# A routed expert kernel whose hidden block H is computed turned, with the gate's residual stationary and the router in nine parts

## The chip, the cores and the metric
One Trainium2 chip, eight cores, each of which runs the same program on its own 2048 rows. A core has a matrix engine (TensorE, PE in the rows; its weight loads are PEld), VectorE (DVE), ScalarE (ACT), GpSimd (POOL) and SyncE (SP, which only issues transfers here), each with an instruction stream of its own, in order, tied by semaphores. The metric is the device time of the slowest core in microseconds (us).

## The reference
```python
xn = _layernorm(x, axis=-1)
x = x + attn(xn, w_qkv, w_proj, b_proj) + ffn(xn, gate_weight, gate_bias, up, down, shared_up, shared_down)

# attn: per row n, softmax over the 16 heads g of q[h].k[g] * 64**-0.5, times v[g]; then a
#       swapaxes + reshape over the sequence, times w_proj.T, + b_proj
# ffn:
scores = sigmoid(x2d @ gate_weight.T)             # 8 experts
sfc = scores + gate_bias                          # 2 groups of 4: keep the group with the larger top-2 sum
topk_idx = top_k(masked sfc, 2);  topk_w = 2.5 * scores[topk_idx] / (sum + 1e-20)
h = einsum('th,eih->tei', x, up);  r2 = relu(h) ** 2
routed = einsum('tei,ehi,te->th', r2, down, cw)   # E=8, I=512, H=1024
shared = relu(x @ shared_up.T) ** 2 @ shared_down.T   # 2048 wide
```
x is (2, 8192, 1024) in float32.

## The kernel before, in words
Every operand is split into a bfloat16 high part and a bfloat16 low part (the rest), and a product is three matmuls: high x high, high x low, low x high. The helper `three` (lines 628 to 632) issues them, so most matmuls carry the lines 630, 631 and 632.

**The dense stream.** TensorE walks 512 half slots h (0 to 511), 128 for each of four chunks of 512 rows. `dense(h)` issues twelve matmuls of 512 columns with half of a weight slot: in each chunk first v (half slots 0 to 15), then q and k (16 to 47), shared up (48 to 79), shared down and the projection (80 to 127). After `dense(h)` TensorE does the side stages that `stages()` (line 53) lists at h. ACT and VectorE walk the same list: in each half slot first the EARLY stages (the splits W, WL, U, X, XL and the row stages), then the eviction of the dense results (ACT on odd half slots, VectorE on even ones, and v and the outputs at single ones), then the other side stages. The final sort puts HL, TR and TX first among those of a half slot. Nothing is scheduled at run time: the table is the order.

**The first chunk** also prepares: 64 weight slots are split (W on ACT, WL on VectorE) and written back, and the 16 tiles of router rows t (every five half slots) are normalised, split, transposed (RX, RY) and multiplied with the gate weights (G, at half slots 6 to 81). In G the 8 columns of gate weights are stationary and 128 rows move: 24 matmuls for a tile, into 8 partitions of PSUM tile `pr`. For every four tiles ACT copies them out (LA) and TensorE turns them back (LT). The router (`route`, on VectorE) is a chain of small steps, each waiting for the last; it ran in four parts at half slots 95, 98, 101 and 104, with TensorE's counting of tokens (in stage RT 3) at 104. Stages TO and TI turn slots into token lists, for the gathers on GpSimd (GX the rows, GU and GD the expert weights).

**The routed blocks.** 39 blocks q of 128 slots, one every 7 half slots; block q begins at b = 132 + 7q:
- TX (both halves) transposes the gathered rows into `xgt`, through PSUM tile `po`; ACT copies the first half out, VectorE the second.
- U: each block needs 16 units of expert weights of 128 x 512, which ACT casts to the high part (L1340) and VectorE subtracts to the low part (L1102), into a ring of five. Unit n's cast waits until TensorE has used unit n-5.
- H, in two halves: 24 matmuls of 512 columns into `pr`, the rows of xgt stationary, units 0 to 7 moving. The result is slots by hidden units.
- ACT then does relu, square and the cast to the high part (L1427, L1429, L1431); VectorE the low part (stage HL, L1223), into `rhl`.
- TR: eight transposes (L846) back into `pr`, which VectorE copies to `r2t` (L1230).
- Y, in two halves: `r2t` stationary, units 8 to 15 moving, 24 matmuls of 512 columns, into `po` and `pr`. YS stores them.
Before its first matmul Y waits for r2t and for ACT's copy (L1420) of the next block's first TX half, since both use `po`.

Of the kernel before, what the change touches and what calls it, by code (L numbers as in the profile page):

```python
# [52 lines left out]
def stages():  # L53
# [75 lines left out]
    for q in range(NQ):  # L129
        b = first + 7 * q  # L130
        for d, us in ((1, (5, 6, 7, 8)), (2, (9, 10)), (3, (11, 12)), (5, (13, 14, 15, 16)),
                      (6, (17, 18)), (7, (19, 20))):
            for u in us:
                n = 16 * q + u
                if n < 16 * NQ:
                    put(b + d, "U", n // 16, n % 16)
        put(b, "H", q, 0)
        put(b + 1, "H", q, 1)
        put(b + 2, "HL", q)
        if q + 1 < NQ:  # L140
            put(b + 2, "TX", q + 1, 0)
        put(b + 3, "TR", q)
# [15 lines left out]
    for stages_ in at:  # L158
        stages_.sort(key=lambda s: s[0] not in ("HL", "TR", "TX"))
# [3 lines left out]
def build_nc():  # L163
# [27 lines left out]
    with ExitStack() as _st:  # L191
# [39 lines left out]
        prb, pob = pr[:, :].bitcast(BF16), po[:, :].bitcast(BF16)  # L231
# [14 lines left out]
        rhl = RT[:, 2048:2560].bitcast(BF16)  # L246
# [3 lines left out]
        lgt = RT[0:8, 1024:1536]  # L250
# [12 lines left out]
        c_mask, c_id8, c_eps = cs[:, 92:124], cs[0:8, 124:132], cs[:, 132:133]  # L263
# [24 lines left out]
        pe_d, pe_g, pe_lt, pe_rt = sig("pe_d"), sig("pe_g"), sig("pe_lt"), sig("pe_rt")  # L288
        pe_s, pe_o, pe_b, pe_ti, a_b = sig("pe_s"), sig("pe_o"), sig("pe_b"), sig("pe_ti"), sig("a_b")
        v_oh, v_tid, a_mb = sig("v_oh"), sig("v_tid"), sig("a_mb")  # L290
        pe_tx, pe_tr, pe_xt, a_xt, v_xt = sig("pe_tx"), sig("pe_tr"), sig("pe_xt"), \
# [9 lines left out]
        v_hl, v_tx, v_tr, v_y, v_cc = sig("v_hl"), sig("v_tx"), sig("v_tr"), sig("v_y"), sig("v_cc")  # L301
        a_c, a_w, a_x, a_row = sig("a_c"), sig("a_w"), sig("a_x"), sig("a_row")
        a_la, a_rt, a_ln, a_rstd = sig("a_la"), sig("a_rt"), sig("a_ln"), sig("a_rstd")
# [323 lines left out]
        def tensor_prog(E):  # L627
# [84 lines left out]
            def stage(s):  # L712
# [35 lines left out]
                elif k == "G":  # L748
# [6 lines left out]
                    elif t % 4 == 0:  # L755
                        E.wait_ge(*v_lg.at(t // 4 - 1))
                    o = 128 * (t % 4)
                    for kc in range(8):
                        m = three(pr[0:8, o:o + 128], ghl[:, 8 * kc:8 * kc + 8],
                                  ghl[:, 64 + 8 * kc:72 + 8 * kc], hi[:, 128 * kc:128 * kc + 128],  # L760
                                  lo[:, 128 * kc:128 * kc + 128], kc == 0, kc == 7)
                    m.then_inc(*pe_g.up(t))
                elif k == "LT":
                    c = s[1]
                    E.wait_ge(*a_la.at(c))
                    for t in range(4):
# [3 lines left out]
                elif k == "RT" and s[1] == 3:  # L770
# [59 lines left out]
                elif k == "H":  # L830
# [48 lines left out]
        def vector_prog(E):  # L879
# [58 lines left out]
            def route(part):  # L938
# [5 lines left out]
                if part == 0:  # L944
# [15 lines left out]
                                         ALU.mult), "r", 5)  # L960
                    done(E.reduce_max(km, v3(a, 32), AX.X), "r", 6)
# [6 lines left out]
                elif part == 1:  # L968
# [9 lines left out]
                    src = sf  # L978
                    for k, oh in ((0, oh1), (1, oh2)):
                        m1, km = tmp(7, 16), tmp(7)[:, 16:32]  # L980
                        done(E.reduce_max(m1, v3(src), AX.X), "r", 20 + 10 * k)
                        done(E.tensor_tensor(v3(a), v3(src),
                                             m1.unsqueeze(2).broadcast_to([128, 16, 8]),
                                             ALU.is_equal), "r", 21 + 10 * k)
                        done(E.tensor_tensor(v3(a), v3(a),
                                             c_d8.unsqueeze(1).broadcast_to([128, 16, 8]),
                                             ALU.mult), "r", 22 + 10 * k)
                        done(E.reduce_max(km, v3(a), AX.X), "r", 23 + 10 * k)
# [597 lines left out]
```

## Time and profile before
| | |
|---|---|
| median of 3 runs | 2063.15 us (2058.83 to 2153.68) |
| the profiled execution's own time | 2062.33 us |
| its span, slowest core (core 2) | 2060.8 us |
| spans of the eight cores | 2035.5 to 2060.8 us |
| mean granted TensorE clock, core 2 | 0.983 |
| TensorE busy | 1937.4 us (94%) |
| VectorE busy | 1165.4 us (57%) |
| ScalarE busy | 934.6 us (45%) |
| GpSimd busy | 492.6 us (24%) |

A matmul's busy time is its own duration, and consecutive ones overlap: what counts for the stream is the distance from one start to the next. In a row of the timeline the first number is the start in us from the span's start, the second the time to the end of the group, and "x8" the number of instructions. A bracket gives the idle time of that engine before the row and what ended it. The granted clock is 1.00 at the upper of TensorE's two levels (2.4 GHz) and 0.50 at the lower (1.2 GHz). Lines are those of the kernel before.

### The profile page before, as it was taken

To read this page: it belongs to the slowest core of one execution; us is meant where nothing else is said; L and a number is where in the kernel's file an instruction comes from. 1 tells how busy PE (TensorE), PEld (TensorE's weight loads), DVE (VectorE), ACT (ScalarE), POOL (GpSimd) and SP (SyncE) were. 2 spreads that over 40 slices of the span, in tenths; PEclk is the share of its full clock that TensorE was granted. 3 is DMA by queue.
4 is the path that set the end of the run, shared out by engine and by line. 5 is a ranking of instruction groups with operands and counts; after the bars stand their busy time and mean duration, and the time that the engine had idled before them with its cause. 6 is when DMAs were issued, how large, how long until landed. Compare 5 with 4: busy or idle time off the path is not lost.

```text
span 2060.8 us, 34926 instructions; the slowest of 8 cores (2035.5 to 2060.8 us)
## 1 busy us (share of the span) xinstructions
PE 1937.4 (94%) x11291; PEld 927.4 (45%) x11291; DVE 1165.4 (57%) x2057; ACT 934.6 (45%) x1714; POOL 492.6 (24%) x547
## 2 busy tenths in 40 slices
PE   5999999799999989999999999998999999999999
PEld 2445444344444444444444444444444444444444
DVE  5666767762565665666544565565556445456630
ACT  3466764212555555544444555565344445334200
POOL 1111121112323322223323322222223322111100
PEclk9999999899999999999999999999999999999999
DMA  7778768666535324346455443433543335667662
GB/s 238 249 263 272 228 223 277 215 211 216 172 93 182 100 79 143 108 124 217 139 179 177 154 144 93 153 109 88 174 118 129 121 112 174 222 217 262 224 225 82
DMA packets 180888, 355.67 MB, mean 173 GB/s; under 512 B 81739, under 2 KB 82403, under 8 KB 180710
## 3 DMA queue, kind: packets, MB, share of 16 engines
q1 hardware_dynamic: 112310, 234.26, 36.4%
q0 software_dynamic: 68400, 119.17, 17.5%
q8 instruction: 95, 1.56, 0.3%
q14 instruction: 83, 0.68, 0.1%
HBM read 391.49 MB, written 91.76 MB: 235 GB/s over the span
## 4 chain that ended last, share of the span: by engine, by line
PE 69%; DVE 12%; issue 7%; ACT 7%; DMA 3%; SPq 1%; ACTq 0%; DVEq 0%; POOL 0%; another core or an unknown queue 0%; POOLq 0%
PE d L630 15%; PE d L632 15%; PE d L631 15%; PE pr L630 5%; PE pr L632 4%; PE pr L631 4%; ACT wu L1340 2%; DVE wu L1102 2%; DVE pc L1175 2%; PE po L630 2%; PE po L632 1%; PE po L631 1%; PE po L826 1%; PE ps L814 1%; DMA ew<-xa_rows 1%
## 5 line engine op out<-in xcount | busy, mean ns | idle before, releaser
L1102 DVE TENSOR_TENSOR wu<-ew,wu 128x512 bf16<-128x512 f32 x624 | 397.7, 687 | 464.5 <-ACT wu L1340 452.4
L600 POOL DMA_INDIRECT ew<-wexp,widx x312 | 343.7, 1102 | 782.3 <-DVE wu L1102 712.8
L630 PE MATMUL d<-xb,wr 128*128 128x512 bf16 x1024 | 391.8, 383 | 0.0
L632 PE MATMUL d<-xb,wr 128*128 128x512 bf16 x1024 | 390.9, 382 | 0.0
L631 PE MATMUL d<-xb,wr 128*128 128x512 bf16 x1024 | 390.9, 382 | 0.0
L1340 ACT CAST wu<-ew 128x512 bf16<-128x512 f32 x624 | 354.1, 617 | 80.2 <-PE pr L632 60.6
L630 PE MATMUL d<-wr,xb 128*128 128x512 bf16 x512 | 197.7, 386 | 18.6 <-DVE xb L1138 9.0
L630 PE MATMUL d<-wr,r 128*128 128x512 bf16 x512 | 198.0, 387 | 3.3 <-DVE wr L1096 3.3
L631 PE MATMUL d<-wr,xb 128*128 128x512 bf16 x512 | 197.5, 386 | 0.0
L631 PE MATMUL d<-wr,r 128*128 128x512 bf16 x512 | 197.4, 385 | 0.0
L632 PE MATMUL d<-wr,r 128*128 128x512 bf16 x512 | 197.3, 385 | 0.0
L632 PE MATMUL d<-wr,xb 128*128 128x512 bf16 x512 | 197.1, 385 | 0.0
L630 PE MATMUL pr<-wu,rt 128*128 128x512 bf16 x468 | 177.4, 379 | 18.0 <-DVE wu L1102 15.4
L632 PE MATMUL pr<-wu,rt 128*128 128x512 bf16 x468 | 177.6, 380 | 0.0
L631 PE MATMUL pr<-wu,rt 128*128 128x512 bf16 x468 | 177.3, 379 | 0.0
L632 PEld LDWEIGHTS d<-xb,wr 128*128 128x128 bf16 x1024 | 100.8, 98 | 122.9 <-issue 3.6
L1290 ACT CAST qk<-d 64x256 bf16<-64x256 f32 x256 | 94.8, 370 | 127.9 <-PE d L632 118.4
L630 PEld LDWEIGHTS d<-xb,wr 128*128 128x128 bf16 x1024 | 100.7, 98 | 114.0 <-issue 3.9
L631 PEld LDWEIGHTS d<-xb,wr 128*128 128x128 bf16 x1024 | 100.9, 99 | 109.9 <-issue 3.8
L895 DVE TENSOR_TENSOR qk<-d,qk 64x256 bf16<-64x256 f32 x256 | 107.8, 421 | 46.5 <-ACT qk L1290 39.7
L563 POOL DMA_DIRECT2D w_hl<-wr x64 | 35.8, 560 | 235.8 <-DVE wr L1096 234.5
L1437 ACT COPY rt<-po 128x512 f32<-128x512 f32 x39 | 22.8, 585 | 146.9 <-PE po L632 146.8
(207 smaller groups left out, 2418.1 us busy)
## 6 DMA issues: line engine op xcount, KB each, us to landing
wr<-w_hl SPq DMA_DIRECT2D x192, 512.0 KB
ew<-wdense SPq DMA_DIRECT2D x64, 512.0 KB, 5.6
w_hl<-wr POOLq DMA_DIRECT2D x64, 512.0 KB, 6.9
y_d<-rt SPq DMA_DIRECT2D x78, 256.0 KB
ew<-xr_rows SPq DMA_DIRECT2D x20, 512.0 KB, 7.8
ew<-xa_rows SPq DMA_DIRECT2D x16, 512.0 KB, 7.2
xs<-xa_t SPq DMA_DIRECT2D x32, 256.0 KB, 5.1
xn_rows<-ew POOLq DMA_DIRECT2D x16, 512.0 KB, 5.1
```

The costliest lines, as they stand in the source:

```text
L563: E.dma_start(out=w_hl[n], in_=wslot(n)).then_inc(*st_w[n % 4].up(n))
L600: E.indirect_dma_start(out=(ed if down else eu)[i], out_offset=None, in_=wexp[down][i], in_offset=bass.IndirectOffsetOnAxis(ap=widx[:, q:q ...
L630: E.matmul(o, ah, bh, start=start, stop=False)
L631: E.matmul(o, ah, bl, start=False, stop=False)
L632: return E.matmul(o, al, bh, start=False, stop=stop)
L814: m = E.matmul(ps[64 * u:64 * u + 64, 128 * i:128 * i + 128], vt[:, o:o + 64], pt[:, 128 * g:128 * g + 128], start=st, stop=sp)
L895: m = E.tensor_tensor(head_of(L, j, p, u), dk[j % 4][64 * p:64 * p + 64, 256 * u:256 * u + 256] .rearrange("p (a x) -> p a x", x=2 if j < ...
L1102: E.tensor_sub(lo, src, hi).then_inc(*v_ul.up(q, u))
L1175: m = E.tensor_tensor(p[r, :].rearrange("p (a t g) -> p a t g", a=8, t=2), ps[r, :].rearrange("p (a g t) -> p a t g", a=8, g=16) [:, :, 2 ...
L1290: m = E.copy(head_of(qh if j < 8 else kh, j, p, u), dk[j % 4][64 * p:64 * p + 64, 256 * u:256 * u + 256] .rearrange("p (a x) -> p a x", x= ...
L1340: E.copy(hi, src).then_inc(*a_u.up(q, u))
L1437: E.copy(yo[1], po[:, :]).then_inc(*a_y.up(q))
```

## The change
Four edits go together.
1. **H turned.** The expert's up weights are stationary (128 x 128 pieces of the unit) and the rows move: 96 matmuls of 128 columns for a block in place of 24 of 512. The result comes out as hidden units by slots, which is what Y takes, so ACT and VectorE write the high and the low part straight into `r2t`. TR, its transposes, its copy and `rhl` are gone. The host lays the up weights out anew: a unit now holds two pieces of the contraction by 256 hidden units. Each half of H walks its four units twice, waits for them in the first pass and frees them in the second.
2. **The table of a block.** H's second half moves from b+1 to b+2, HL and the next block's first TX half from b+2 to b+3; units 9 to 12 are all split at b+3 (9 and 10 were at b+2). Y stays at b+4 and b+5.
3. **The gate.** The rows' high part is stationary against 16 columns (both parts of the gate weights), then the low part against 8: 16 matmuls a tile. VectorE adds the two sums (a reduction for each tile) straight into `lg`. LA and LT are gone. G of a tile now waits for the reduction of the tile before.
4. **The router** is cut in nine parts, two half slots apart from 83, with TensorE's counting as stage RM at 92; TO and TI come at 104, 108, 110 and 112 (they were at 108, 110, 114 and 116).

The core of the diff:
```diff
-        if t % 4 == 3:
-            put(h + 6, "LA", t // 4)
-            put(h + 7, "LT", t // 4)
...
-    for i in range(4):
-        put(95 + 3 * i, "RT", i)
+    for i in range(9):
+        put(83 + 2 * i, "RT", i)
+    put(92, "RM")
     for i in range(2):
-        put(108 + 6 * i, "TO", i)
-        put(110 + 6 * i, "TI", i)
+        put(104 + 6 * i, "TO", i)
+        put(108 + 4 * i, "TI", i)
...
-        for d, us in ((1, (5, 6, 7, 8)), (2, (9, 10)), (3, (11, 12)), (5, (13, 14, 15, 16)),
+        for d, us in ((1, (5, 6, 7, 8)), (3, (9, 10, 11, 12)), (5, (13, 14, 15, 16)),
                       (6, (17, 18)), (7, (19, 20))):
             for u in us:
                 n = 16 * q + u
                 if n < 16 * NQ:
                     put(b + d, "U", n // 16, n % 16)
         put(b, "H", q, 0)
-        put(b + 1, "H", q, 1)
-        put(b + 2, "HL", q)
+        put(b + 2, "H", q, 1)
+        put(b + 3, "HL", q)
         if q + 1 < NQ:
-            put(b + 2, "TX", q + 1, 0)
-        put(b + 3, "TR", q)
+            put(b + 3, "TX", q + 1, 0)
         put(b + 4, "Y", q, 0)
...
-                    elif t % 4 == 0:
-                        E.wait_ge(*v_lg.at(t // 4 - 1))
-                    o = 128 * (t % 4)
+                    else:
+                        E.wait_ge(*v_lg.at(t - 1))
+                    g = ghl[:, :].rearrange("p (a k e) -> p k a e", a=2, k=8)
                     for kc in range(8):
-                        m = three(pr[0:8, o:o + 128], ghl[:, 8 * kc:8 * kc + 8],
-                                  ghl[:, 64 + 8 * kc:72 + 8 * kc], hi[:, 128 * kc:128 * kc + 128],
-                                  lo[:, 128 * kc:128 * kc + 128], kc == 0, kc == 7)
+                        r = slice(128 * kc, 128 * kc + 128)
+                        E.matmul(pr[:, 0:16], hi[:, r], g[:, kc], start=kc == 0, stop=False)
+                        m = E.matmul(pr[:, 0:8], lo[:, r], g[:, kc, 0], start=False, stop=kc == 7)
                     m.then_inc(*pe_g.up(t))
-                elif k == "LT":
-                    c = s[1]
-                    E.wait_ge(*a_la.at(c))
-                    for t in range(4):
-                        m = E.transpose(pr[:, 8 * t:8 * t + 8], lgt[:, 128 * t:128 * t + 128],
-                                        c_id8)
-                    m.then_inc(*pe_lt.up(c))
...
-                    for kc in range(4 * n, 4 * n + 4):
-                        _, wh, wl = unit(q, kc)
-                        E.wait_ge(*v_ul.at(q, kc))
-                        three(pr[:, :], xgt[:, 128 * kc:128 * kc + 128],
-                              xgt[:, 1024 + 128 * kc:1152 + 128 * kc], wh, wl,
-                              kc == 0, kc == 7).then_inc(*pe_u.up(q, kc))
-                elif k == "TR":
-                    q = s[1]
-                    E.wait_ge(*v_hl.at(q))
-                    for i in range(8):
-                        m = E.transpose(prb[:, 128 * i:128 * i + 128],
-                                        rhl[:, 128 * i:128 * i + 128], idb[:, :])
-                    m.then_inc(*pe_tr.up(q))
+
+                    for i in (2 * n, 2 * n + 1):
+                        for kc in range(8):
+                            u, o = 4 * n + kc // 2, 256 * (kc % 2) + 128 * (i % 2)
+                            _, wh, wl = unit(q, u)
+                            if i % 2 == 0 and kc % 2 == 0:
+                                E.wait_ge(*v_ul.at(q, u))
+                            m = three(pr[:, 128 * i:128 * i + 128], wh[:, o:o + 128],
+                                      wl[:, o:o + 128], xgt[:, 128 * kc:128 * kc + 128],
+                                      xgt[:, 1024 + 128 * kc:1152 + 128 * kc], kc == 0, kc == 7)
+                            if i % 2 and kc % 2:
+                                m.then_inc(*pe_u.up(q, u))
                 elif k == "Y":
                     _, q, n = s
                     if n == 0:
...
-                        E.wait_ge(*v_tr.at(q))
+                        E.wait_ge(*v_hl.at(q))
...
-                elif k == "LT":
-                    c = s[1]
-                    E.wait_ge(*pe_lt.at(c))
-                    E.tensor_copy(lg[:, 32 * c:32 * c + 32], pr[:, 0:32]).then_inc(*v_lg.up(c))
+                elif k == "G":
+                    t = s[1]
+                    E.wait_ge(*pe_g.at(t))
+                    E.reduce_sum(lg[:, 8 * t:8 * t + 8],
+                                 pr[:, 0:16].rearrange("p (a e) -> p e a", a=2), AX.X
+                                 ).then_inc(*v_lg.up(t))
...
-                    E.tensor_sub(rhl[:, 512:1024], yo[0], rhl[:, 0:512]
+                    E.tensor_sub(r2t[:, 512:1024], yo[0], r2t[:, 0:512]
                                  ).then_inc(*v_hl.up(q))
-                elif k == "TR":
-                    q = s[1]
-                    E.wait_ge(*pe_tr.at(q))
-                    if q:
-                        E.wait_ge(*pe_u.at(q - 1, 15))
-                    E.tensor_copy(r2t, prb).then_inc(*v_tr.up(q))
...
-                elif k == "LA":
-                    c = s[1]
-                    E.wait_ge(*pe_g.at(4 * c + 3))
-                    E.copy(lgt, pr[0:8, :]).then_inc(*a_la.up(c))
...
-                        E.wait_ge(*pe_tr.at(q - 1))
+                        E.wait_ge(*pe_u.at(q - 1, 15))
                     E.activation(yo[0], pr[:, :], AF.Relu).then_inc(*a_hr.up(q))
                     E.wait_ge(*a_hr.at(q))
                     E.square(yo[0], yo[0]).then_inc(*a_hs.up(q))
                     E.wait_ge(*a_hs.at(q))
-                    E.copy(rhl[:, 0:512], yo[0]).then_inc(*a_hh.up(q))
+                    E.copy(r2t[:, 0:512], yo[0]).then_inc(*a_hh.up(q))
...
-    we[0] = up.reshape(8, 512, 4, 2, 128).transpose(2, 0, 4, 3, 1).reshape(4, 8, 128, 1024)
+
+    we[0] = up.reshape(8, 2, 256, 2, 4, 128).transpose(1, 3, 0, 5, 4, 2).reshape(4, 8, 128, 1024)
...
```

**How it moves instructions.** VectorE, the quiet block that starts at half slot 139. In the rows before, L1102 is a unit's low part, L1219 TX's copy, L1223 HL, L1230 the copy of the turned block, L912 an eviction of v, L1235 Y's copy:
```order
L1235 COPY rt<-pr 128x512
L1102 TENSOR_TENSOR wu<-ew,wu 128x512 x2
L1219 COPY rt<-po 128x1024
L1102 TENSOR_TENSOR wu<-ew,wu 128x512 x8
L1223 TENSOR_TENSOR rt<-rt 128x512
L1102 TENSOR_TENSOR wu<-ew,wu 128x512 x2
L1230 COPY rt<-pr 128x1024
L912 TENSOR_TENSOR xo<-d,xo 128x8x64 x4
```
The same place with the change (L1094 a unit's low part, L1213 TX's copy, L1217 HL, L899 the eviction of v):
```order
L1223 COPY rt<-pr 128x512
L1094 TENSOR_TENSOR wu<-ew,wu 128x512 x2
L1213 COPY rt<-po 128x1024
L1094 TENSOR_TENSOR wu<-ew,wu 128x512 x10
L1217 TENSOR_TENSOR rt<-rt 128x512
L899 TENSOR_TENSOR xo<-d,xo 128x8x64 x4
```
Ten units stand ahead of HL where eight stood, and the copy behind it is gone.

ACT, the block of the q and k stage that starts at half slot 146. Before: L1340 is a unit's cast, L1290 the casts of the q and k eviction, L1427 to L1431 relu, square and cast of H, L1420 TX's copy:
```order
L1427 ACTIVATE rt<-pr 128x512
L1429 ACTIVATE rt<-rt 128x512
L1431 CAST rt<-rt 128x512
L1340 CAST wu<-ew 128x512 x2
L1420 COPY rt<-po 128x1024
L1340 CAST wu<-ew 128x512 x2
L1290 CAST qk<-d 64x128x2 x4
```
With the change (L1411 to L1415 relu, square and cast, L1328 a unit's cast, L1278 the eviction, L1404 TX's copy):
```order
L1411 ACTIVATE rt<-pr 128x512
L1413 ACTIVATE rt<-rt 128x512
L1415 CAST rt<-rt 128x512
L1328 CAST wu<-ew 128x512 x4
L1278 CAST qk<-d 64x128x2 x4
L1404 COPY rt<-po 128x1024
```
Four unit casts and the eviction now stand ahead of TX's copy, where two unit casts stood.

VectorE, the end of the router's first part, half slot 83 and on, with the change (the router's steps are L933 to L956, L1208 a low part of the attention's output, L1088 WL, L1102 and L1107 the statistics of a row tile, L1169 and L1179 the attention's scores):
```order
L942 TENSOR_TENSOR rt<-rt 128x128
L945 TENSOR_TENSOR rt<-rt,cs 128x128
L1208 TENSOR_TENSOR xb<-ps,xb 128x4x128
L1088 TENSOR_TENSOR wr<-ew,wr 128x1024
L1102 BN_STATS bns<-ew 128x6 x2
L1107 BN_AGGR agg<-bns 128x2
L950 TENSOR_REDUCE rt<-rt 128x32
L951 TENSOR_TENSOR rt<-rt 128x128
L954 SCALAR_TENSOR_TENSOR rt<-rt 128x128
L955 TENSOR_REDUCE rt<-rt 128x32
L956 TENSOR_TENSOR rt<-rt 128x32
L1169 TENSOR_TENSOR pc<-ps,cs 32x256 x4
```
The steps L942 to L956 stood in one piece behind half slot 95; now a weight's split and a row tile's statistics come between them.

## Rows read from the trace of the kernel before

**Rows 1.** Page, part 1: busy us (share of the span) instructions.
```profile
PE 1937.4 (94%) x11291; PEld 927.4 (45%) x11291; DVE 1165.4 (57%) x2057; ACT 934.6 (45%) x1714; POOL 492.6 (24%) x547
```

**Rows 2.** Waits of TensorE: line <- waited for: us, times, longest.
```profile
PE po L630 <- DVE rt L1230: 20.2, 10, 3.3
...
PE pr L630 <- DVE wu L1102: 15.4, 13, 2.1
...
PE pr L846 <- DVE rt L1223: 12.9, 10, 2.7
...
PE pr L767 <- ACT rt L1387: 3.7, 3, 2.1
...
PE pr L630 <- DVE rt L1219: 2.2, 3, 1.0
```

**Rows 3.** Timeline, TensorE, a quiet block: start us, us, instruction.
```profile
1001.22 0.38 PE L630 MATMUL d<-wr,r 128*128 128x512 bf16 x1
...
1003.81 0.61 PE L826 MATMUL po<-idb,rt 128*128 128x128 bf16 x8
...
1004.26 0.38 PE L630 MATMUL d<-wr,r 128*128 128x512 bf16 x1
```

**Rows 4.** Groups by line and shape: busy us, mean ns, idle.
```profile
L826 PEld LDWEIGHTS po<-idb,rt 128*128 128x128 bf16 x624 | 41.6, 98 | 21.7 <-issue 3.6
...
L1420 ACT COPY rt<-po 128x1024 bf16<-128x1024 bf16 x39 | 39.4, 1010 | 31.6 <-PE po L826 31.5
```

**Rows 5.** Timeline, TensorE, first and last gate matmul of a tile.
```profile
54.19 0.22 PE L630 MATMUL pr<-xb,ghl 128*8 128x128 bf16 x1
...
55.47 0.22 PE L632 MATMUL pr<-xb,ghl 128*8 128x128 bf16 x1
```

**Rows 6.** Timeline, TensorE, stage TI at half slot 110.
```profile
431.65 0.56 PE L728 MATMUL pr<-rt 128*128 128x39 bf16 x16
...
432.06 0.56 PE L732 MATMUL po<-rt 128*128 128x39 bf16 x16
```

**Rows 7.** Timeline, unit casts and lows in a quiet block.
```profile
996.82 2.17 ACT L1340 CAST wu<-ew 128x512 bf16<-128x512 f32 x4
...
997.54 2.50 DVE L1102 TENSOR_TENSOR wu<-ew,wu 128x512 bf16<-128x512 f32 x4 [1.33 <-ACT wu L1340]
...
1003.52 1.13 ACT L1340 CAST wu<-ew 128x512 bf16<-128x512 f32 x2
...
1004.24 1.29 DVE L1102 TENSOR_TENSOR wu<-ew,wu 128x512 bf16<-128x512 f32 x2 [3.60 <-ACT wu L1340]
```

**Rows 8.** Timeline, a block in the q/k stage, then one in shared-up.
```profile
568.61 1.73 DVE L895 TENSOR_TENSOR qk<-d,qk 64x256 bf16<-64x256 f32 x4
...
570.37 0.69 DVE L1223 TENSOR_TENSOR rt<-rt 128x512 bf16<-128x512 f32 x1
...
570.45 1.54 ACT L1290 CAST qk<-d 64x256 bf16<-64x256 f32 x4 [0.78 <-PE d L632]
...
571.21 0.61 PE L846 MATMUL pr<-idb,rt 128*128 128x128 bf16 x8 [1.15 <-DVE rt L1223]
...
771.46 0.59 ACT L1304 ACTIVATE rel<-d 128x512 f32<-128x512 f32 x1
...
772.86 0.62 ACT L1308 CAST r<-rel 128x512 bf16<-128x512 f32 x1
```

**Rows 9.** Busy time of a stretch (columns named in the row), then timeline.
```profile
329.11:431.65 102.54, 84.63 (x485) 38.00 (x484) 75.19 (x165) 28.53 (x54) 11.87 (x28) 0.92 0.68 214
...
388.56 0.29 DVE L989 TENSOR_TENSOR rt<-rt 128x128 f32<-128x128 f32 x1
...
390.40 0.59 PE L630 MATMUL d<-wr,xb 128*128 128x512 bf16 x1 [4.61 <-DVE wr L1096]
...
410.57 0.17 DVE L1015 COPY rt<-pr 128x8 f32<-128x8 f32 x1 [4.21 <-PE pr L780]
...
420.61 0.18 DVE L1060 CAST widx<-rt 128x39 uint32<-128x39 f32 x1
```

More of the change, by code:

```diff
@@ L158, in stages @@
     for stages_ in at:
-        stages_.sort(key=lambda s: s[0] not in ("HL", "TR", "TX"))
+        stages_.sort(key=lambda s: s[0] not in ("HL", "TX"))
     return at
@@ L230, in build_nc @@
         pr = _st.enter_context(nc.psum_tensor("pr", [128, 512], F32))
-        prb, pob = pr[:, :].bitcast(BF16), po[:, :].bitcast(BF16)
+        pob = po[:, :].bitcast(BF16)
         eu = [EW[:, 1024 * i:1024 * i + 1024] for i in range(4)]
@@ L245, in build_nc @@
         xgt = RT[:, 1024:2048].bitcast(BF16)
-        rhl = RT[:, 2048:2560].bitcast(BF16)
         r2t = RT[:, 2560:3072].bitcast(BF16)
@@ L262, in build_nc @@
         c_k128, c_q39, c_p = cs[:, 20:36], cs[:, 36:75], cs[:, 75:76]
-        c_mask, c_id8, c_eps = cs[:, 92:124], cs[0:8, 124:132], cs[:, 132:133]
+        c_mask = cs[:, 92:124]
         qh, ql, kh, kl = (qk[:, 4096 * i:4096 * i + 4096] for i in range(4))
@@ L960, in route @@
                                          ALU.mult), "r", 5)
+                elif part == 1:
+                    m1, m2, km = tmp(7, 32), tmp(7)[:, 32:64], tmp(7)[:, 64:96]
                     done(E.reduce_max(km, v3(a, 32), AX.X), "r", 6)
@@ L967, in route @@
                     done(E.tensor_tensor(m1, m1, m2, ALU.add), "r", 10)
-                elif part == 1:
+                elif part == 2:
                     gs = tmp(7, 32).rearrange("p (t g) -> p t g", g=2)
@@ L977, in route @@
                                              [128, 32, 4]), ALU.mult), "r", 13)
[L978 to L988, printed above, removed]
-                        done(E.tensor_tensor(v3(oh), v3(a),
-                                             km.unsqueeze(2).broadcast_to([128, 16, 8]),
-                                             ALU.is_equal), "r", 24 + 10 * k)
-                        if k == 0:
-                            done(E.scalar_tensor_tensor(b, oh1, -BIG, sf, ALU.mult, ALU.add),
-                                 "r", 25)
-                            src = b
-                elif part == 2:
@@ new lines, in route @@
+                if part in (2, 3):
+                    k, oh, src = part - 2, (oh1, oh2)[part - 2], (sf, b)[part - 2]
+                    m1, km = tmp(7, 16), tmp(7)[:, 16:32]
+                    done(E.reduce_max(m1, v3(src), AX.X), "r", 20 + 10 * k)
+                    done(E.tensor_tensor(v3(a), v3(src),
+                                         m1.unsqueeze(2).broadcast_to([128, 16, 8]),
+                                         ALU.is_equal), "r", 21 + 10 * k)
+                    done(E.tensor_tensor(v3(a), v3(a),
+                                         c_d8.unsqueeze(1).broadcast_to([128, 16, 8]),
+                                         ALU.mult), "r", 22 + 10 * k)
+                    done(E.reduce_max(km, v3(a), AX.X), "r", 23 + 10 * k)
+                    done(E.tensor_tensor(v3(oh), v3(a),
+                                         km.unsqueeze(2).broadcast_to([128, 16, 8]),
+                                         ALU.is_equal), "r", 24 + 10 * k)
+                    if k == 0:
+                        done(E.scalar_tensor_tensor(b, oh1, -BIG, sf, ALU.mult, ALU.add),
+                             "r", 25)
+                elif part == 4:
@@ L1002, in route @@
                     done(E.reduce_sum(w01[:, 16:32], v3(b), AX.X), "r", 43)
+                elif part == 5:
                     z = tmp(7, 16)
@@ L1010, in route @@
                         done(E.tensor_tensor(w, w, z, ALU.mult), "r", 48 + j)
-                else:
+                elif part == 6:
                     E.wait_ge(*pe_rt.at())
@@ L1031, in route @@
                     done(E.tensor_tensor(b, sf, oh2, ALU.mult), "r", 75)
+                elif part == 7:
                     sl = tmp(7)[:, 32:64]
@@ L1042, in route @@
                     E.tensor_copy(tmp(14)[:, 96:128], pu).then_inc(*v_rt.up("slots"))
+                elif part == 8:
+                    et = tmp(7)[:, 16:24]
                     big = tmp(8, 39 * 8).rearrange("p (q e) -> p q e", e=8)
```

13 lines of the change are left out of this document (6 added, 7 removed).

## The prediction

> **What bounds the kernel now.** I read the busy shares first: TensorE is busy 1937.4 of the span's 2060.8 us [rows 1], so a saving counts only if it shortens TensorE's stream or one of its waits. Then TensorE's waits in the routed stretch, 520 to 1760 us: 20.2 us at Y's first half for the copy of r2t (L1230), 15.4 us for unit lows (L1102), 12.9 us at TR for HL (L1223), and in the first stage 3.7 us at LT for LA's copy [rows 2]. With 2.2 us of waits for the x copy, the routed waits that the change can touch are 50.7 us. Last the stretch from half slot 83 (its O stage starts at 329.11) to 110 (TI at 431.65): 102.5 us, in which TensorE is busy 84.6 at a mean clock of 0.92 [rows 6, 9]. So 17.9 us idle and about 8 us (0.08 x 102.5) lost to the lower clock level: 26 us.
>
> **TensorE's stream.** A matmul of 512 columns starts every 216 ns (twelve from 1001.22 to 1003.81), and eight transposes of 128 columns, each with its own 128x128 load, take 0.45 us, 56 ns each (1003.81 to 1004.26) [rows 3]. Twenty-four gate matmuls of 128 columns lie 55.7 ns apart (54.19 to 55.47) [rows 5].
> - TR goes: 39 x 0.45 = -17.5 us.
> - H turned: the columns stay (24 x 512 = 96 x 128), the count grows fourfold. 96 x 55.7 ns = 5.35 us in place of 24 x 216 = 5.18: +0.17 per block, +7 us over 39. Its price is the least sure. From below it is 0 (216/4 = 54 ns, no cost per instruction), from above the whole load of 98 ns [rows 4]: 3744 x (98 - 54) = +165 us. I take 55.7: the transposes have the same load and the same columns, and TI's 32 matmuls with fresh 128x128 loads and 39 columns start every 26 ns (16 in 0.41 us) [rows 6], so a load needs no more than 26 ns of the stream. What no row shows is a run of 48 of them.
> The Trainium skill, "TensorE: Matmul & The Clock Gate", section "Back-to-back issue gap", gives about 81 ns for each matmul of 128 columns in a stream of load and matmul pairs. By it the sum would be 3744 x 27 ns = 101 us higher; these rows speak against it for runs of 8 and 32, none for 48.
> - Gate: per tile 24 x 55.7 ns = 1.34 us become 16 matmuls of 16 or 8 columns with full loads. TI's rate makes them 0.41 us: -0.93 x 16 = -14.9. LA and LT go: -3.7 us of wait [rows 2] and some 0.9 of transposes. Together -19.5 us. In exchange VectorE does 16 small reductions where it did 4 copies, and waits there until TensorE reaches G; weights are due three half slots later, which covers it. The stage's other waits (the tile copies and the x rows) sit on ACT, VectorE and transfers and don't get shorter, so some of the gain becomes wait there. I keep 14; the ends are 0 and 19.5.
>
> **Router.** The 44 steps of the last part, mostly narrow ones, take 10.2 us (410.57 to 420.79); a step of 128 columns is busy 0.29 us [rows 9], some 0.39 with the gap to the step that depends on it. With 35 of these ahead that is 24 us of VectorE. Before, they came in lumps of 3.4 to 10.2 us between half slots 95 and 104, and one lump made the wait of 4.61 us at 390.40. Now nine parts of 1.7 to 5.1 us lie from 83 to 99. The stream alone needs 27 x 2.59 + 4.8 (S, O, RM, bias) = 75 us to half slot 110. VectorE is busy 75.2 there already [rows 9], and its small steps add gaps of some 8: it has 83 us to do. So the stall cannot vanish. It is worse in the first half: up to 96 VectorE also has the attention stages, and 2.9 us of router come on top for each two half slots of 6.1 us of stream. I put VectorE's lag at 14 us in place of 26, without the lower clock: -12 us (ends: 0, and -18 where only 83 us bind). RM and TI move with it; RM waits for a part issued one half slot earlier. POOL's and SP's orders are unchanged, and the expert gathers still start after weight 63 is split.
>
> **Y's wait, the term that eats the gain.** Let T be the end of H's second half (1001.22, when the dense matmul follows) [rows 3]. Between T and Y stand two dense half slots and TX: 2.59 + 0.45 + 2.59 = 5.63 us. ACT's relu, square and copy end so that the next cast starts at T+2.30 (1003.52), VectorE's first low 0.72 behind it (1004.24) [rows 7]. The order now puts four units (9 to 12) ahead of HL where two stood. Four lows take 2.50 [rows 7], so HL (0.69) starts at T+5.43 and ends at T+6.12; from HL's end to TensorE's start are 0.15 us (570.37 + 0.69 to 571.21) [rows 8]. Y is ready at T+6.27: a wait of 0.64 in a quiet block. Before, TR had the same 5.63 but two units less, and the second copy had a half slot of its own.
> - 16 quiet blocks: 16 x 0.64 = 10; two of them (the first, and the one at half slot 356) have four more evictions in between, about +2.3 each, and X casts add 1: 16 us.
> - 6 blocks in the q/k stage with an even start: ACT's four qk casts (1.54) [rows 8] now stand ahead of TX's copy (1.01) [rows 4], which Y also waits for. Four unit casts from T+2.30 last 2.17 [rows 7], then T+5.9, then T+6.9: wait 1.4 each, 8 us.
> - 4 with an odd start: VectorE's four qk lows (1.73) [rows 8] stand ahead of HL: wait 2.4 each, 10 us.
> - 13 with the shared-up and attention stages: the same walk, with ACT's relu, square and cast (2.0, from 771.46 to 773.48) [rows 8] ahead of TX's copy, a further 1 to 2 us where an exp or the four P casts stand ahead of relu, less 0.65 for each S or O that TensorE has in between. Block by block this gives 0 to 3.9, in sum 20 us.
> Together 54 us where TR and Y waited 33.1. Of the 17.6 us of other waits, those inside H's second half (3.6) go, since H's halves are now two half slots apart, and VectorE has 0.69 us less per block; but a half of H frees its units only in its last quarter and wants the fourth 0.9 us earlier. I leave 11. The waits cost 65 in place of 50.7: +15 us. Waits of 3 us are followed by matmuls at the lower clock here; there will be a few more of them: +3.
>
> **Sum**, against the profiled execution (2062.33 us, span 2060.8): gate -14, router -12, TR -17.5, H +7, waits +15, clock +3: -18.5, so 2044 us. Its time lies 0.8 below the runs' median of 2063.15, within their ordinary spread.
>
> **Rivals.**
> - A: the cover holds. If the units don't delay HL (casts run ahead, or the waits shift to where TensorE waits anyway), Y's 54 us shrink to 0 to 20 and the time is 1990 to 2010. For it: the copy L1230, the longest wait now, is gone altogether. Against it: order and durations above leave no room in a quiet block. 0.12.
> - B, the other side: the run of 48 loads doesn't keep 56 ns. From 4.9 ns more per matmul (18.5 us / 3744) the change loses, from 16 ns it is over 2% slower; at half of the load exposed (+22 ns) 2044 + 83 = 2127 us, with all of it about 2200. For it: the load takes 98 ns, and each turned matmul has only 54 of its own to hide it. Against it: 26 ns in TI. 0.06.
> The stream rate in the same section of the skill would give 2044 + 94 = 2138 us, inside that case.
> - C: gate and router give nothing because VectorE and ACT pace both stretches. Then 2044 + 26 = 2070. For it: 75.2 us busy plus gaps against 75 of stream. Against it: a wait of 4.61 us and half-clock stretches that lumps alone explain. 0.14.
> - Forecast: 0.65, own range 2028 to 2060. Other mixtures: 0.03.
>
> The range 2010 to 2078 leaves out most of A and B and takes in C and the ends of gate and router. Two per cent (41 us) is about what a measurement tells from no change. Faster by more means under 2022: A and a little of the forecast's tail, 0.14. Slower by more means over 2104: most of B, 0.05. Within: 0.81.
>
> **What would show it.** Right: no TR rows; turned matmuls 56 ns apart; 16 gate matmuls in 0.41 us; TensorE waiting at Y's first matmul for HL (VectorE) or TX's copy (ACT), 0.6 us in quiet blocks, 1.4 and 2.4 in turn in the q/k stage, some 54 us in all; half slots 83 to 110 in 90 us with no long stretch of lower clock. Wrong: a spacing over 60 ns in H (B); no wait at Y in quiet blocks (A); TensorE idle in 83 to 99 by 20 us or more (C).

## The result

The changed kernel takes 2072.05 us (median of 11 runs, 2065.19 to 2118.99), the kernel before 2062.18 us beside it (11 runs, 2055.91 to 2272.0). The ratio is 1.0052, with an interval of 1.0031 to 1.0073: about 10 us slower, where the forecast said 18.5 us faster. The profiled execution took 2071.68 us; its slowest core is core 1 (span 2069.8). Over the eight cores the mean span went from 2047.0 to 2056.4 us, +9.4. (Some executions of any of these kernels have one die at a lower clock; ratios leave them out, so where a median below lies higher than its ratio says, the ratio is to be read.)

TensorE's work shrank as forecast and its span grew. Page of the changed kernel, busy us (share of the span) and instructions, against [rows 1]:
```profile
PE 1913.8 (92%) x13643; PEld 1016.6 (49%) x13643; DVE 1137.8 (55%) x2030; ACT 926.9 (45%) x1710; POOL 490.0 (24%) x547
```
So the loss is in waits and in the clock. Waits of TensorE on core 1, 480 to 1780 us (line <- waited for: us in total, times, longest), against [rows 2]:
```profile
PE po L625 <- DVE rt L1217: 28.6, 21, 3.4
PE pr L625 <- DVE wu L1094: 23.7, 14, 3.4
PE po L625 <- ACT rt L1404: 18.6, 10, 4.5
PE d L689 <- DVE xo L918: 3.6, 2, 3.1
PE d L625 <- DVE xo L899: 3.5, 2, 3.0
PE ps L787 <- DVE xb L1208: 2.7, 2, 1.7
```
The first and third rows are Y's first matmul, held by HL (VectorE) or by TX's copy (ACT): 47 us in 31 of 39 blocks. The last three are evictions and attention stages just before Y for which VectorE is late in the same way; with them about 56 us stand at Y. The second row is H and Y's second half held by a unit's low part.

TensorE's timeline, changed kernel, core 1 (start us, us, instruction, idle before): a gate tile's first and last matmul and the dense one behind, the same of a half of H, and one quiet block up to Y, against [rows 3, 5].
```profile
53.52 0.17 PE L755 MATMUL pr<-ghl,xb 128*128 128x16 bf16 x1
...
53.90 0.17 PE L756 MATMUL pr<-ghl,xb 128*128 128x8 bf16 x1
53.92 0.38 PE L625 MATMUL d<-wr,xb 128*128 128x512 bf16 x1
...
1029.30 0.22 PE L627 MATMUL pr<-rt,wu 128*128 128x128 bf16 x1
...
1031.95 0.61 PE L814 MATMUL po<-idb,rt 128*128 128x128 bf16 x8
...
1035.83 0.38 PE L625 MATMUL po<-wu,rt 128*128 128x512 bf16 x1 [0.69 <-DVE rt L1217]
...
1049.22 0.22 PE L625 MATMUL pr<-rt,wu 128*128 128x128 bf16 x1
1049.28 0.22 PE L626 MATMUL pr<-rt,wu 128*128 128x128 bf16 x1
```
Sixteen gate matmuls take 0.40 us. A half of H has 48 turned matmuls; the distance between two is 55.7 ns (those from 1049.45 to 1051.79 are 42 steps of it). Y waits 0.69 us in a quiet block (0.64 was worked out, by another way of counting; see the part on the prediction). ACT and VectorE in that block show why:
```profile
1031.66 2.17 ACT L1328 CAST wu<-ew 128x512 bf16<-128x512 f32 x4
1033.74 1.00 ACT L1404 COPY rt<-po 128x1024 bf16<-128x1024 bf16 x1
...
1032.37 2.50 DVE L1094 TENSOR_TENSOR wu<-ew,wu 128x512 bf16<-128x512 f32 x4 [7.30 <-ACT wu L1328]
1034.79 0.68 DVE L1217 TENSOR_TENSOR rt<-rt 128x512 bf16<-128x512 f32 x1
```
Four lows stand ahead of HL, which ends at 1035.47; before, two stood there [rows 7].

**What a wait sets off.** A block with an odd start in the q/k stage, both engines in order of time:
```profile
586.38 1.73 DVE L882 TENSOR_TENSOR qk<-d,qk 64x256 bf16<-64x256 f32 x4
588.14 0.69 DVE L1217 TENSOR_TENSOR rt<-rt 128x512 bf16<-128x512 f32 x1
...
589.22 0.38 PE L625 MATMUL po<-wu,rt 128*128 128x512 bf16 x1 [2.60 <-DVE rt L1217]
589.44 0.53 PE L626 MATMUL po<-wu,rt 128*128 128x512 bf16 x1
589.76 0.63 PE L627 MATMUL po<-wu,rt 128*128 128x512 bf16 x1
590.18 0.63 PE L625 MATMUL po<-wu,rt 128*128 128x512 bf16 x1
```
After 2.60 us of waiting the matmuls start 0.43 us apart in place of 0.216, the lower of the two levels, and stay there for some 3 us. Core 1 has 11 such stretches between 480 and 1780 us, nine of some 3 us and two of some 7 us, and each begins in a wait of 2.57 us or more or just behind one: seven at Y or at the eviction before it, three at H's first half, one at Y's second. (Of the 13 waits of that length two have none with them.) The kernel before has 5 on its core 1, at waits of 1.99 to 3.32 us. I sum each stretch of 20 us times one minus its granted clock from 500 to 1760 us, as the mean of eight cores: 7.7 us before, 16.9 us after.

**Where the 9.4 us are.** From the end of block 0's H to that of block 38's, the mean core took 1233.5 us before and 1260.6 us after, +27. Its start lies 16 us earlier; the second half of H itself sits one half slot (2.6 us) later than before, so what precedes is 19 us shorter.

### The profile page after: what moved, and what is told of

Read it like the earlier page. It is cut to its first block, busy times and chain, and to the rows that moved or that the text cites. A ratio compares the mean times of both kernels' runs of the same rounds, so it can differ in the third digit from the quotient of the medians.

```text
span 2069.8 us, 39499 instructions; the slowest of 8 cores (2046.1 to 2069.8 us)
## 1 busy us (share of the span) xinstructions
PE 1913.8 (92%) x13643; PEld 1016.6 (49%) x13643; DVE 1137.8 (55%) x2030; ACT 926.9 (45%) x1710; POOL 490.0 (24%) x547
## 4 chain that ended last, share of the span: by engine, by line
PE 64%; DVE 15%; ACT 9%; issue 8%; DMA 2%; ACTq 1%; DVEq 0%; POOL 0%; another core or an unknown queue 0%; SPq 0%; POOLq 0%
PE d L625 14%; PE d L626 14%; PE d L627 14%; PE pr L625 5%; PE pr L627 5%; PE pr L626 4%; DVE wu L1094 3%; ACT wu L1328 2%; DVE pc L1169 2%; PE po L625 2%; PE po L627 1%; PE po L626 1%; DVE bns L1102 1%; DMA ew<-xa_rows 1%; ACT rt L1413 1%
## 5 line engine op out<-in xcount | busy, mean ns | idle before, releaser
L1094 DVE TENSOR_TENSOR wu<-ew,wu 128x512 bf16<-128x512 f32 x624 | 393.0, 686 | 508.6 <-ACT wu L1328 501.6
L1328 ACT CAST wu<-ew 128x512 bf16<-128x512 f32 x624 | 346.0, 616 | 131.3 <-PE pr L627 116.9
L625 PE MATMUL pr<-rt,wu 128*128 128x128 bf16 x1248 | 218.1, 221 | 19.1 <-DVE wu L1094 15.3
L626 PE MATMUL pr<-rt,wu 128*128 128x128 bf16 x1248 | 218.1, 221 | 0.8 <-issue 0.8
L627 PE MATMUL pr<-rt,wu 128*128 128x128 bf16 x1248 | 218.3, 221 | 0.0
L1278 ACT CAST qk<-d 64x256 bf16<-64x256 f32 x256 | 94.7, 370 | 116.6 <-PE d L627 112.7
L625 PEld LDWEIGHTS pr<-rt,wu 128*128 128x128 bf16 x1248 | 123.5, 99 | 32.0 <-issue 23.9
L882 DVE TENSOR_TENSOR qk<-d,qk 64x256 bf16<-64x256 f32 x256 | 107.9, 421 | 46.1 <-ACT qk L1278 42.3
L626 PEld LDWEIGHTS pr<-rt,wu 128*128 128x128 bf16 x1248 | 123.5, 99 | 7.8 <-issue 0.6
```

The source lines that it names most:

```text
L625: E.matmul(o, ah, bh, start=start, stop=False)
L626: E.matmul(o, ah, bl, start=False, stop=False)
L627: return E.matmul(o, al, bh, start=False, stop=stop)
L882: m = E.tensor_tensor(head_of(L, j, p, u), dk[j % 4][64 * p:64 * p + 64, 256 * u:256 * u + 256] .rearrange("p (a x) -> p a x", x=2 if j < ...
L1094: E.tensor_sub(lo, src, hi).then_inc(*v_ul.up(q, u))
L1278: m = E.copy(head_of(qh if j < 8 else kh, j, p, u), dk[j % 4][64 * p:64 * p + 64, 256 * u:256 * u + 256] .rearrange("p (a x) -> p a x", x= ...
```

## The experiments

Theory 1: gate and router gave about what was forecast, the turned H itself costs nothing, and the loss is in the new block table: HL and TX's copy stand behind four units, more unit waits come with it, and the clock follows the waits. The rivals were the load stream, a cover that no table could give, and the limits of ACT and VectorE.

**1. Gate alone** on the kernel before (G, its reduction, no LA and LT).
```diff
-                        m = three(pr[0:8, o:o + 128], ghl[:, 8 * kc:8 * kc + 8], ...
+                        E.matmul(pr[:, 0:16], hi[:, r], g[:, kc], start=kc == 0, stop=False)
+                        m = E.matmul(pr[:, 0:8], lo[:, r], g[:, kc, 0], start=False, stop=kc == 7)
```


> The kernel before with the gate's part of the change alone (rows stationary, 16 or 8 columns moving, no LA and LT). Theory 1, gate and router give about 20 us together and the routed blocks take 30: 8 to 15 us faster than before, 16 gate matmuls in 0.41 us. Theory 2, the first stage is paced by ScalarE, VectorE and transfers, so the gate gives nothing: within 3 us of before, with longer waits of TensorE for the tile copies and row copies.


Measured: 2050.32 us, ratio 0.9947 (0.9928 to 0.9966), 11 us faster. The gate's term was 14.

**2. Router alone** on the kernel before.
```diff
-        put(95 + 3 * i, "RT", i)
+        put(83 + 2 * i, "RT", i)
```


> The kernel before with the router alone in nine parts from half slot 83. Theory 1: 6 to 14 us faster than before, no wait over 4 us for a weight's split between 366 and 432 us, though one for the attention's low part or an eviction. Theory 2, VectorE is the bound in this stretch: within 3 us of before.


Measured: 2049.65 us, ratio 0.9949 (0.993 to 0.9968), 10.5 us faster. The term was 12.

**3. Gate and router together**, H unturned.


> The kernel before with the gate part and the router part together, H unturned and its table as before. Each alone gave 11 and 10.5 us. Theory 1 (the two savings add, since they lie in different stretches): the routed part starts 20 us or more earlier, 2039 to 2046. Rival (part of them is the same wait, ACT and VectorE pacing the first stage): 13 to 18 us earlier in all, 2046 to 2053, which is what the changed kernel showed, whose last half of block 0's H ends 19 us earlier once its later half slot is counted.


Measured: 2044.04 us, ratio 0.9904 (0.9876 to 0.9933), 20 us faster. The two add up, within their intervals.

**4. Turned H and its block table alone** on the kernel before. The first run gave no ratio (the cores' spans in its profile are 2065.7 to 2086.4 us); the second is the same kernel.


> The kernel before with H turned and the new table of a block alone. Theory 1, all of the loss is here: 25 to 35 us slower than before, in the stretch of the 39 blocks (1240 us there before, 1270 in the changed kernel). Theory 2: 5 to 15 us slower.

> The kernel before with the turned H and the new block table alone, run again, since its times gave no ratio the first time. From the profile of the first run its cores of the undisturbed die lie some 18 us above those of the kernel before. Theory 1 (the routed stretch is longer by 24 to 30 us, nothing is gained elsewhere): 2083 to 2095, ratio 1.010 to 1.015. Rival (the turned H costs no more than 10 us by itself, and the loss in the changed kernel comes from gate or router shifting the blocks against the x tiles): 2064 to 2075.


Measured: 2092.69 us, ratio 1.0136 (1.0109 to 1.0162), 28 us slower. Waits of TensorE on its core 2, 480 to 1780 us:
```profile
PE po L629 <- DVE rt L1221: 27.6, 20, 3.1
PE pr L629 <- DVE wu L1100: 23.0, 14, 3.4
PE po L629 <- ACT rt L1412: 19.9, 10, 5.2
```
They are those of the changed kernel. Experiments 3 and 4 sum to +8 us, where the changed kernel showed +10: the loss lies in this part alone, worth +28 where I had +7.5.

**5. The changed kernel with the old table**: turned H, but H's second half at b+1, HL and TX at b+2, units 9 and 10 at b+2, 11 and 12 at b+3.
```diff
-        for d, us in ((1, (5, 6, 7, 8)), (3, (9, 10, 11, 12)), (5, (13, 14, 15, 16)),
+        for d, us in ((1, (5, 6, 7, 8)), (2, (9, 10)), (3, (11, 12)), (5, (13, 14, 15, 16)),
-        put(b + 2, "H", q, 1)
-        put(b + 3, "HL", q)
+        put(b + 1, "H", q, 1)
+        put(b + 2, "HL", q)
-            put(b + 3, "TX", q + 1, 0)
+            put(b + 2, "TX", q + 1, 0)
```


> The changed kernel (gate, router and turned H) with the table of the kernel before: H's second half at b+1, HL and TX's first half at b+2, units 9 and 10 at b+2, 11 and 12 at b+3; Y still at b+4, where it now has three dense half slots and TX of slack. Theory 1, the new table makes the waits at Y: they vanish (47 us of idle time), 2005 to 2025 us. Rival, the turned H itself is at fault, since it frees its units in its last quarter: TensorE waits for units within H instead, 2045 us or more.


Measured: 2015.78 us (2012.54 to 2032.98), ratio 0.981 (0.9769 to 0.9852), 56 us less than the changed kernel. Waits of TensorE on its core 7, 480 to 1780 us, the three longest rows:
```profile
PE pr L627 <- DVE wu L1096: 28.1, 18, 3.5
PE pr L627 <- DVE rt L1215: 3.8, 2, 2.3
PE po L627 <- DVE wu L1096: 2.9, 2, 1.5
```
No wait for HL or TX's copy is left at Y. The mean clock loss, counted as above, is 9.1 us in place of 16.9. The new table cost 50 us by the ratios (1.0052 less 0.981) and 56 by the medians. Of this kernel's 39 us of gain gate and router are 20 (experiment 3), so the turned H with the old table is worth some 19 us.

**6. HL first.** The changed kernel, with HL among the EARLY stages of VectorE.
```diff
-EARLY = ("W", "WL", "U", "X", "XL", "R", "RN", "RL")
+EARLY = ("W", "WL", "U", "X", "XL", "R", "RN", "RL", "HL")
```


> The changed kernel with HL ahead of the four units 9 to 12 on VectorE at half slot b+3 (and ahead of that half slot's eviction). Theory 1, the order of VectorE makes 21 of the waits at Y: the 28.6 us for HL go, in quiet blocks too (a period of 29.8 to 29.9 us in place of 30.4), the 18.6 us for TX's copy stay; 30 to 40 us faster than the changed kernel, 2032 to 2042 us. Rival, VectorE, which now stands still until HL's input is there, is late with the units: waits for units take what HL gave back, 2060 us or more.


Measured: ratio 0.9937 (0.99 to 0.9975), 13 us faster than before and 24 less than the changed kernel; median 2057.43 of 13 runs. Less than the 2032 to 2042 us expected. Waits on core 7 of its profile (granted clock 0.976; on core 3, at 0.980, the same three waits are 21.5, 17.1 and 9.0 us):
```profile
PE pr L625 <- DVE wu L1094: 25.4, 14, 3.5
PE po L625 <- ACT rt L1404: 21.6, 10, 5.5
PE po L625 <- DVE wu L1094: 10.7, 4, 2.8
```
HL is gone as a cause, but Y's first matmuls now wait for a unit that HL was put ahead of, and TX's copy stays.

**7. TX's first half later**: at b+5, so that Y needn't wait for its copy.
```diff
-            put(b + 3, "TX", q + 1, 0)
...
+            put(b + 5, "TX", q + 1, 0)
...
-                            E.wait_ge(*a_tx.at(q + 1))
```
(TX's first half now waits for ACT's copy of the last Y out of `po`, since it comes behind Y's first half; that line of the edit is left out here.)


> The changed kernel with the next block's first TX half moved from b+3, ahead of Y, to b+5, between Y's halves' dense work, so that Y no longer waits for ACT's copy of it. Theory 1 (Y waits for the later of HL on VectorE and TX's copy on ACT, and HL is the later one in most blocks): only what the copy adds beyond HL goes, 18.6 us of waits under the copy's name in the changed kernel at the most, of which HL takes over a part: 3 to 15 us faster than the changed kernel (2057 to 2069), HL named at nearly every Y wait. Rival (the copy is what holds Y): the waits halve and the time falls by 25 us or more, under 2047.


Measured: no clear ratio (1.0114, 0.9958 to 1.027). Cores 0 to 3 of its profile have clocks of 0.981 and 0.982 and a median span of 2056.2 us, where the kernel before beside it has 2039.7 and 2039.8 on the same cores in two of its runs (2058.26 and 2054.82 us): +16. The same comparison for the changed kernel is 2062.6 against 2053.0, +10. So nothing was gained, where 3 to 15 us were expected. Waits of TensorE on core 3:
```profile
PE po L624 <- DVE rt L1214: 45.7, 30, 2.9
PE pr L624 <- DVE wu L1091: 12.7, 12, 2.6
PE po L813 <- ACT rt L1418: 7.5, 5, 2.2
```
HL holds Y in 30 blocks and for 45.7 us in all, where HL and the copy together had 47.2. This doesn't make HL the later of the two everywhere. In the ten blocks where the copy was named, Y now waits less (the 4.46 us at 759.30 became 2.61, two waits of 0.88 became 0.15), so there the copy had been the later one. In the quiet blocks the wait for HL grew from 0.69 to 1.03 us, since TX's 0.45 us of work no longer lies between H and Y. The one gave what the other took.

**8. Both**: HL first and TX at b+5.


> The changed kernel with HL ahead of the four unit lows on VectorE and TX's first half at b+5. Theory 1 (the waits at Y are nearly all due to what stands ahead of HL and of TX's copy): Y's waits of 50 us go to under 8, the unit waits grow, since units 9 to 12 are now needed soonest, 28 to 35 us; by the size of what the run with HL first alone gained (some 20 us of 52) 2030 to 2048, by the full term 2008 to 2025. Rival (the stall only moves on to the units 8 to 10 that Y takes first): Y's waits stay at 25 us or more under a unit's name and the time is within 10 us of the run with HL first alone, 2042 to 2058.


Measured: 2039.63 us, ratio 0.9844 (0.9713 to 0.9976). Its mean span is 2007.6 us, 49 below the changed kernel's, and near that of the kernel with the old table (2001.1). On core 5:
```profile
PE pr L624 <- DVE wu L1091: 16.9, 13, 3.5
PE po L813 <- ACT rt L1418: 9.9, 5, 2.1
...
PE po L624 <- DVE wu L1091: 2.3, 3, 0.8
PE po L624 <- DVE rt L1214: 1.4, 3, 0.6
```
Y's waits fell to 3.7 us. The 9.9 us at L813 are new: TX's transposes wait for ACT's copy of Y's first half, in the same five blocks in which Y's second half waited 8.4 us for units in the changed kernel. H's first half waits 15.7 us for units, as before this edit (15.3). The interval is too wide to choose between 2025 and 2048.

**9. Units freed in one go.** Experiment 5's kernel with H's loops exchanged: for each piece of the contraction both blocks of hidden units, so that a unit is used up before the next is touched. The two blocks share a start and a stop.
```diff
-                    for i in (2 * n, 2 * n + 1):
-                        for kc in range(8):
+                    for kc in range(8):
+                        for i in (2 * n, 2 * n + 1):
...
-                                      xgt[:, 1024 + 128 * kc:1152 + 128 * kc], kc == 0, kc == 7)
+                                      xgt[:, 1024 + 128 * kc:1152 + 128 * kc],
+                                      kc == 0 and i % 2 == 0, kc == 7 and i % 2 == 1)
```


> The kernel with the old table of a block (2016 us) with H's loops exchanged: for each piece of the contraction both blocks of 128 hidden units, so that each unit is used in one go and freed at a quarter, a half and three quarters of H in place of its last quarter. Theory 1, the turned order's late release costs within H: the 28.1 us that TensorE waits for units shrink by 8 to 15 us, 2000 to 2010 us. Rival, VectorE's and ScalarE's lag behind the attention stages makes these waits whatever the release: within 4 us of 2016.


Measured: 2002.9 us (lowest 1995.28), ratio 0.9675 (0.9611 to 0.9739): the fastest kernel here, 3% below the kernel before. On core 7:
```profile
PE pr L627 <- DVE wu L1097: 19.8, 11, 3.0
PE ps L804 <- DVE ptl L1201: 3.4, 2, 1.9
```
Unit waits went from 28.1 to 19.8 us, the mean clock loss from 9.1 to 4.2, the mean span from 2001.1 to 1986.9. All of it is at H's first half (16.0 to 6.9 us); Y's second half has 9.1 and 9.0, and H's second half 3.0 and 3.8.

**10. The exchanged loops alone** in the changed kernel.


> The changed kernel with H's loops exchanged and nothing else: the table, HL and TX stay. Theory 1 (of the 28 us of unit waits in H and at Y's second half a good part is due to units being freed only in the last quarter of a half): unit waits at H's first half and at Y's second 8 to 13 us less, Y's first-half waits unchanged at about 50, time 8 to 13 us below the changed kernel, 2059 to 2064. Rival (the unit waits are the tail of Y's stall, which delays ACT and VectorE by as much): no change beyond 3 us, 2069 to 2075.


Measured: 2062.01 us, ratio 0.9974 (0.9917 to 1.003), mean span 2043.2, 13 below the changed kernel's. On core 7:
```profile
PE po L625 <- DVE rt L1218: 29.0, 22, 3.6
PE po L625 <- ACT rt L1405: 18.4, 10, 3.8
PE pr L625 <- DVE wu L1095: 15.1, 8, 2.7
```
Y's waits are the same in sum (47.4 and 47.2 us). Unit waits are 8.6 us shorter, again all at H's first half (15.3 to 6.7); Y's second half has 8.4 us in both. With 3.5 us less of clock loss that is the 13 us, within 1.

**11. Loops exchanged and both stalls at Y lifted** (experiments 8 and 9 in one).


> The kernel with HL first and TX at b+5, and H's loops exchanged so that each unit is freed in one go (start with the first, stop with the last matmul of the two blocks of columns). Theory 1 (a half of H that walks its units twice frees them late, and this feeds the unit waits): unit waits 8 to 15 us less than with the loops as they were, time 10 to 20 us less than with HL first and TX later alone. Rival (the unit waits are set by ACT's and VectorE's load alone): within 4 us of it.


Measured: 2034.43 us median of 5 runs, no ratio; mean span 1995.3, 12 below experiment 8. On core 7:
```profile
PE po L813 <- ACT rt L1419: 9.9, 5, 2.2
PE pr L624 <- DVE wu L1092: 8.2, 6, 2.4
```

## Why the prediction was wrong, step by step

The forecast gave the turned part +7.5 us (TR -17.5, H +7, waits +15, clock +3) and gate and router -26. They measured +28 and -20. Both missed upwards, and together they turned the sign. The step that failed is the waits: the term "I leave 11", which put no price on units that are freed late, and behind it the +3 for the clock.

- **TR -17.5: right.** No transposes of H are left. In the quiet blocks of experiment 5, where Y does not wait, a block takes 29.6 us in place of 29.8, which is -0.45 and +0.17.
- **H at 55.7 ns: right.** The load (99 ns mean in this kernel) stayed hidden in runs of 48, and rival B fell. The Trainium skill, "TensorE: Matmul & The Clock Gate", section "Back-to-back issue gap", has about 81 ns for such a stream; here the measured 55.7 decides. (The prediction counts that rate once from 54 ns, 101 us more, and once from 55.7, 94 us more; it is the same rate.)
- **Y's waits, 54 us: right in place and nearly in size.** 47.2 at Y and some 9 just before it. Quiet blocks 0.69 (0.64 said), q/k stage 1.4 and 2.57 in turn (1.4 and 2.4 said). The two ways of counting differ, though. The forecast counts from the moment when the next matmul would have started; a row counts from the end of the matmul before. Here T is 1029.36 and HL ends at 1035.47, T+6.11 (6.12 said), but Y starts 0.36 us behind it, not 0.15, a figure that I had taken from a transpose. By the forecast's way the wait is 0.84 us, so that the closeness of 56 to 54 is in part luck. Rival A fell; experiment 5 took these waits away by the table alone, experiment 8 by HL and TX together, while either of the two alone (6 and 7) left more than half of them.
- **"I leave 11" for the other waits: the step that failed most.** They are 28 us on core 1 where 11 were left: 15.3 at H's first half, 8.4 at Y's second, the rest small or without a named cause. (Before, the units cost 6.8 us there, 4.8 at H's second half and 4.7 at Y's second.) I had named the mechanism, "a half of H frees its units only in its last quarter", and set no price on it. Exchanging the loops shows the price: 8.6 us at H's first half with the new table (experiment 10), 9.1 with the old one (experiment 9). It leaves Y's second half as it was. What waits there is not the tail of Y's stall either: with the old table, which has no such stall, it is 9.1 us. Why it is more than the 4.7 of the kernel before stays open. What it looks like, in the attention stage, changed kernel, core 1:
```profile
849.07 1.65 ACT L1390 CAST pth<-pt 32x256 bf16<-32x256 f32 x4 [3.93 <-DVE pt L1192]
850.74 1.14 ACT L1328 CAST wu<-ew 128x512 bf16<-128x512 f32 x2
...
851.46 1.29 DVE L1094 TENSOR_TENSOR wu<-ew,wu 128x512 bf16<-128x512 f32 x2 [2.53 <-ACT wu L1328]
...
852.30 0.24 PE L625 MATMUL pr<-rt,wu 128*128 128x128 bf16 x1 [3.01 <-DVE wu L1094]
```
  The cast of the units stands behind the softmax's casts, which came late; H waits 3.01 us for their low parts.
- **Clock +3: too small, +9.** My own walk through the blocks had four waits of 2.4 us and several up to 3.9. I priced them as "a few more". The row at 589.22 shows that a wait of 2.6 us can already drop the clock, and each stretch at half speed costs half of its length. The terms now sum, all as means of the eight cores from the end of block 0's H to that of block 38's: -17.5 + 7 + 25.3 (idle time, 56.0 to 81.3) + 9.2 = +24, where +27 was measured. The 3 left are about what the waits cost beyond their rows (14 more of them on a core, some 0.16 us each, see the last section; an estimate). That the clock's loss comes from the waits is shown as far as it falls with them: 7.5 to 9.7 us in experiments 5, 8 and 11, 4.2 in experiment 9, 13.4 in experiment 10, where Y's waits remain.
- **Router -12: 10.5 by itself, by another road.** Half slots 83 to 110 took 102.5 us; now their first stage starts at 316.98, TI of half slot 108 at 406.73 and that of 112 at 417.90, so 110 is at about 412.5: 95.5 us, not 90. I had the lower clock vanish. It did not. The first parts of the router made a lump of their own ahead of the low parts that stage O needs (the wait at 339.83), and a long wait for an eviction stayed (at 390.70), for which no cause is shown. VectorE and TensorE, changed kernel, core 1, then the two halves of that stretch (busy us by engine, clock, DMA share, GB/s as named in [rows 9]):
```profile
337.29 0.29 DVE L982 SCALAR_TENSOR_TENSOR rt<-rt 128x128 f32<-128x128 f32 x1
337.76 1.71 DVE L1198 TENSOR_TENSOR ptl<-pt,pth 32x256 bf16<-32x256 f32 x4 [0.17 <-DVE rt L982]
...
339.83 0.32 PE L802 MATMUL ps<-pth,vt 128*64 128x128 bf16 x2 [5.46 <-DVE ptl L1198]
...
390.70 0.58 PE L689 MATMUL d<-bias,ones 65*128 65x512 bf16 x1 [6.73 <-DVE xo L918]
...
316.98:376.98 60.00, 53.67 (x369) 26.09 (x369) 48.36 (x125) 18.34 (x40) 7.99 (x23) 0.94 0.78 242
376.98:412.74 35.76, 28.03 (x150) 12.42 (x148) 32.22 (x48) 12.16 (x18) 4.05 (x8) 0.90 0.73 233
```
  Two waits of 5.46 and 6.73 us remain where five of 1.8 to 4.9 stood, 14 us of idle for 18, and the clock is 0.94 and 0.90, no better than the 0.92 before. In experiment 2 the mean core ends block 0's H 6.3 us earlier than the kernel before, and its blocks run 2.5 us shorter: only about half of the 12 lies where the forecast put it, and that the total comes close is in part luck.
- **Gate -14: 11 by itself.** The stream shrank as forecast; VectorE and the x tiles gave new waits in its place: up to the last gate matmul TensorE's idle time grew from 42.3 to 47.8 us in the mean core of experiment 1, and the wait of a gate matmul for a copied row tile (`xb`) from 4.0 us in the kernel before to 7.8. Rival C fell: gate and router did give.

A note on size: the forecast error is 28 us. Of it 10 are the idle time in the blocks (25 for 15), 3 what waits cost beyond their rows, 6 the clock, 6 gate and router together; some 3 are not resolved.

## What to carry to other kernels

When a stage is moved so that units or copies stand ahead of the eviction that the next matmul waits for, walk both engines' orders and add three things: the stall itself, the waits for units when a loop frees the ring's slots late, and the half clock with the long waits. A saving of TensorE time that is paid with a wait is no saving; here the same turned H cost 28 us with one order of the side stages and gave some 19 with another, and with gate, router and loops that free each ring slot in one go the kernel came out 3% below the one before.

## What the runs showed that I had not expected

- A wait of 0.69 us costs some 0.85 us of block time (30.4 us with it, 29.6 without). A row counts the wait from the end of the matmul before, 0.38 us after its start, but in the stream the next one starts 0.216 us after it. The dense matmul ahead of Y starts at 1034.77, Y at 1035.83: 1.06 us in place of 0.216, so 0.84 lost.
- Waits of 2.57 us and more nearly always came with some 3 us or more at half the clock (11 of 13 on core 1), in the kernel before also one of 1.99 us and one of 2.42. Turned matmuls then start 107 ns apart (24 steps from 852.54 to 855.10).
- Two accumulations of 128 columns side by side, walked in turn under one start and one stop, ran at the same distance as one after the other (56 ns, experiment 9's 30 matmuls from 1014.88 to 1016.50).
